# Decoder kernel: first pass with its chains reordered, three top-k rounds moved into it, and fewer dummy products ahead of it

### Which function is being tuned?

```python
# x, ctx: (32, 128, 128) float32; batch of 32 sequences, 128 tokens, width 128
x = x + self_attention(layernorm(x))         # one head, each row keeps its 32 largest scores
#   scores = q @ k.T / sqrt(128); top_k(scores, 32); softmax over those; @ v; @ Wo
x = x + cross_attention(layernorm(x), ctx)   # 16 heads of width 8
#   weights = softmax(Q @ K.T / sqrt(8)); weights @ V
x = x + routed_ffn(layernorm(x))             # each token to the expert of largest affinity, of 8
#   y = feats + relu(h @ w1[e] + b1[e]) @ w2[e] + b2[e]; out = alpha*y + (1-alpha)*feats
```

### What was edited?

On VectorE, the sum of attention output and input (`attention_sum`) is parted from its statistics (`attention_stats`) and the statistics of group 1 go behind two maxima; rounds 1 and 2 of top-k of group 2 go from ahead of the passes into pass 0, and round 3 goes to a later place in it; the softmax weights of group 2 go behind the first maxima of sequence 3, and the last maxima of sequence 3 go ahead of the sum of group 2. On TensorE and ScalarE, pass 0 gets its own order for the context and values of group 2, the normalised rows and queries of group 1, and the probabilities and attention of group 2. The dummy products ahead of `hmax_rows(0, 0)` go from 20 to 2, and the 6 in step 0 are gone.

```diff
--- before.py
+++ after.py
@@ -1100,12 +1100,18 @@
                                       ALU.mult, ALU.max).then_inc(s["probs_n_ready"], 1)
 
             def attention_added(e):
+                attention_sum(e)
+                attention_stats(e)
+
+            def attention_sum(e):
 
                 dve.wait_ge(s["attn_done"], e + 1)
                 if later(e, 1):
                     dve.wait_ge(s["x1_bv_ready"], e)
                     dve.wait_ge(s["xn2_ready"], G * e)
                 dve.tensor_tensor(x1[:, :], cross_bank[:, :], at(x_in, (e % 4) * GS, GS), ALU.add).then_inc(s["x1_ready"], 1)
+
+            def attention_stats(e):
                 norm_stats(dve, 1, x1, 0, e, "x1_ready", e + 1)
                 norm_moments(dve, 1, e)
 
@@ -1170,6 +1176,8 @@
                     self_maxima(e)
                 if has_c:
                     next_maxima(g, 0, 0)
+                if g == 0:
+                    topk(2, 1)
                 if routed_later(f - 1):
                     choose(dve, f - 1)
                     weigh(f - 1)
@@ -1179,8 +1187,8 @@
                 if has_f:
                     normalise(f, 3)
                 if g == 0:
-                    topk(2, 3)
-                if has_e:
+                    topk(2, 2)
+                if has_e and g > 0:
                     self_weights(e)
                 expert_bias(g, 0)
 
@@ -1191,16 +1199,22 @@
                 if routed_later(f - 1):
                     read_counts(f - 1)
 
+                if g == 0:
+                    topk(2, 3)
+
                 if has_c:
                     next_maxima(g, 1, 2)
                     normalise(g, 0)
+                if g == 0:
+                    self_weights(2)
+                    next_maxima(g, 2, 0)
                 if has_e:
                     attention_added(e)
                 if has_c and h + 1 < NG:
                     first_norm(h + 1)
                 expert_bias(g, 1)
 
-                if has_c:
+                if has_c and g > 0:
                     next_maxima(g, 2, 0)
                 if has_s:
                     topk(h, 0)
@@ -1271,11 +1285,10 @@
             for u in range(2, 4):
                 head_max(0, 0, u)
             hmax_split(0, 0)
-            attention_added(1)
-            topk(2, 1)
+            attention_sum(1)
             for u in range(2):
                 head_max(0, 1, u)
-            topk(2, 2)
+            attention_stats(1)
             passes(dve, run)
             normalise(NG - 1, 3)
             output_stats(NG - 1)
@@ -1421,17 +1434,13 @@
 
                 def step(n, before, after):
 
-                    scores_first = isinstance(g, int) and g == 0 and n == 0
                     g1, j1 = following(g, n // 2, 1)
                     if n % 2 == 1 and has_c and g1 < NG:
                         hmax_out(g1, j1)
-                    if not scores_first:
-                        before()
+                    before()
                     if has_c:
                         exps(g, n // 2, n % 2 * 2)
                         exps(g, n // 2, n % 2 * 2 + 1)
-                    if scores_first:
-                        before()
                     after()
                     batches = G * g + n // 2
                     if n % 2 == 0 and has_c and batches > 0:
@@ -1457,18 +1466,21 @@
                 def first_half():
 
                     if g == 0:
-                        step(0, lambda: xn2_out(1), lambda: (cross_queries(1), self_weights(2)))
-                        step(1, lambda: context(2), lambda: (keys(2), xn_out(3)))
-                        step(2, lambda: (values(2), queries(3)), lambda: probs_out(2))
+                        step(0, lambda: context(2), lambda: (keys(2), normed_x1(1), self_weights(2)))
+                        step(1, lambda: values(2), lambda: (xn2_out(1), xn_out(3)))
+                        step(2, lambda: (cross_queries(1), queries(3)), nothing)
+                        step(3, nothing, lambda: (scores_out(3), probs_out(2)))
+                        step(4, lambda: values_out(3), nothing)
+                        step(5, nothing, lambda: (normed_x1(2), normed_x()))
                     else:
                         step(0, lambda: context(e), lambda: (keys(e), self_weights(e)))
                         step(1, lambda: values(e), lambda: xn_out(h))
                         step(2, lambda: queries(h), lambda: probs_out(e))
+                        step(3, nothing, lambda: (scores_out(h), normed_feats()))
+                        step(4, lambda: values_out(h), lambda: feats_out(g - 1))
+                        step(5, lambda: normed_x1(e), normed_x)
 
                 first_half()
-                step(3, nothing, lambda: (scores_out(h), normed_feats()))
-                step(4, lambda: values_out(h), lambda: feats_out(g - 1))
-                step(5, lambda: normed_x1(e), normed_x)
                 step(6, nothing, lambda: xn2_out(e))
                 step(7, lambda: affinity_exp(g - 1), lambda: cross_queries(e))
 
@@ -1504,7 +1516,6 @@
                    .then_inc(s["first_masked"], 1)
             probs_out(1)
             hmax_out(0, 0)
-            normed_x1(1)
             passes(act, run)
             ffn_scalar(act, last_group_part)
 
@@ -1526,11 +1537,6 @@
 
                 for _ in range(n):
                     pe.matmul(s2_bank[:, 0:128], ident[:, :], ident[:, :], start=True, stop=True)
-
-            def keep_awake(n):
-
-                for _ in range(n):
-                    pe.matmul(pvt_bank[:, 2 * S:3 * S], ident[:, :], ident[:, :], start=True, stop=True)
 
             def natural(t, g, j, u):
 
@@ -1612,7 +1618,9 @@
                     pe.wait_ge(s["ctx_loaded"], 16 * (e + 1))
                     if e == 1:
                         pe.wait_ge(s["xv_ready"], 2)
-                    if later(e, 2):
+                    if e == 2:
+                        pe.wait_ge(s["x1_ready"], e)
+                    if later(e, 3):
                         pe.wait_ge(s["xq_ready"], e)
                     transposed(lambda b: ctx_in[:, b * S:(b + 1) * S], cross_bank, e, "consts_made", 5,
                                "ctx_transposed")
@@ -1642,8 +1650,8 @@
             def probs_rows(e):
                 if 0 <= e < NG:
                     pe.wait_ge(s["xv_ready"], 4 if e == 0 else 2 * (e + 1))
-                    if e == 1:
-                        pe.wait_ge(s["xq_ready"], 1)
+                    if 1 <= e < 3:
+                        pe.wait_ge(s["xq_ready"], e)
                     transposed(lambda b: probs_n[:, b * S:(b + 1) * S], cross_bank, e, "probs_n_ready", G * e + G,
                                "probs_transposed")
 
@@ -1686,6 +1694,8 @@
             def xn2_rows(e):
                 if 0 <= e < NG:
                     pe.wait_ge(s["x1_ready"], e + 1)
+                    if e == 1:
+                        pe.wait_ge(s["xv_ready"], 6)
                     if e >= 3:
                         pe.wait_ge(s["feats_t_ready"], e - 2)
                     transposed(lambda b: xn2[:, b * S:(b + 1) * S], cross_bank, e, "xn2_ready", G * (e + 1),
@@ -1763,8 +1769,6 @@
                         s2_shift(g, j, u + 1)
                     if u == 2 and has_c and G * g + j > 0:
                         attended_rows(*following(g, j, -1))
-                    if scores_first:
-                        keep_awake(6)
                     after()
                     if has_c and u == 2:
                         pv(g, j, 0)
@@ -1805,17 +1809,19 @@
                     pass
 
                 if g == 0:
-                    step(0, lambda: xn2_rows(1), lambda: cross_queries(1))
-                    step(1, lambda: context(2), lambda: (cross_keys(2), xn_rows(3)))
-                    step(2, lambda: (cross_values(2), queries(3)), lambda: probs_rows(2))
+                    step(0, lambda: context(2), lambda: cross_keys(2))
+                    step(1, lambda: cross_values(2), lambda: (xn2_rows(1), xn_rows(3)))
+                    step(2, lambda: (cross_queries(1), queries(3)), nothing)
+                    step(3, nothing, lambda: (self_scores(3), probs_rows(2)))
+                    step(4, lambda: (attention(2), self_values(3)), nothing)
                 else:
                     step(0, lambda: context(e), lambda: cross_keys(e))
                     step(1, lambda: cross_values(e), lambda: xn_rows(h))
                     expert_bias(0)
                     step(2, lambda: queries(h), lambda: (probs_rows(e), counts()))
-                step(3, lambda: attention(e), lambda: self_scores(h))
-                expert_bias(1)
-                step(4, lambda: self_values(h), lambda: feats_rows(f))
+                    step(3, lambda: attention(e), lambda: self_scores(h))
+                    expert_bias(1)
+                    step(4, lambda: self_values(h), lambda: feats_rows(f))
                 step(5, nothing, nothing)
                 expert_bias(2)
```

(2 more changed lines are left out.)

### What does the profiler show before the change?

The page is one execution under the profiler, slowest core; times in us unless marked ns, Lnnn a source line. Parts: engine busy times, 40 slices in busy tenths (PEclk is TensorE's granted clock), DMA queues, the critical chain, the costliest instruction groups (busy, mean ns, idle before and its releaser), DMA issues.

```text
span 410.8 us, 11655 instructions
## 1 busy us (share of the span) xinstructions
PE 356.7 (87%) x3567; PEld 254.5 (62%) x3567; DVE 301.4 (73%) x1226; ACT 235.7 (57%) x527; POOL 201.1 (49%) x356
## 2 busy tenths in 40 slices
PE   5988999799989999999998898988959788999980
PEld 4766746455545655555655555655648688999980
DVE  6799866978996997997798767547556566666660
ACT  1465455765965966867756754524526446677740
POOL 4788500401711591682591483751768564444441
PEclk9799999999999999999999999969988989999996
DMA  6112202242412232142111131000131245333310
GB/s 136 52 26 73 60 8 50 55 124 50 105 50 50 66 106 65 40 132 62 28 43 36 27 99 38 28 28 2 53 92 41 90 145 150 100 97 88 98 38 0
DMA packets 30157, 26.98 MB, mean 66 GB/s; under 512 B 5891, under 2 KB 25479, under 8 KB 30096
## 3 DMA queue, kind: packets, MB, share of 16 engines
q1 hardware_dynamic: 26016, 19.59, 18.8%
q0 software_dynamic: 2784, 6.37, 4.5%
q10 hardware_dynamic: 1296, 0.28, 0.5%
HBM read 14.73 MB, written 8.01 MB: 55 GB/s over the span
## 4 chain that ended last, share of the span: by engine, by line
PE 53%; DVE 28%; issue 9%; ACT 5%; DVEq 2%; POOL 1%; ACTq 0%; POOLq 0%
PE s_bank L1566 12%; DVE neg_hmax L999 9%; PE s_bank L421 6%; PE pvt_bank L435 4%; PE pvt_bank L1591 3%; DVE self_room L991 3%; PE self_bank L435 3%; PE cross_bank L1523 2%; PE self_bank L1799 2%; DVE best L985 2%; PE cross_bank L1628 2%; DVE stats L661 2%; PE cross_bank L1655 2%; PE self_bank L1523 2%; PE s_bank L1571 2%
## 5 line engine op out<-in xcount | busy, mean ns | idle before, releaser
L999 DVE TENSOR_REDUCE neg_hmax<-s_bank 128x4 f32<-128x512 f32 x128 | 82.3, 684 | 40.9 <-PE s_bank L1553 40.5
L1309 ACT ACTIVATE weights<-s_bank 128x512 f32<-128x512 f32 x128 | 69.2, 593 | 63.9 <-PE s_bank L1571 63.9
L1553 PE MATMUL s_bank<-k_room,q_room 32*128 32x512 f32 x256 | 87.5, 644 | 0.2 <-DVE neg_hmax L999 0.2
L1566 PE MATMUL s_bank<-q_room,k_room 32*128 32x512 f32 x256 | 76.7, 646 | 0.0
L507 POOL DMA_INDIRECT out<-x_in,k_room x39 | 37.9, 972 | 40.7 <-DVE x_in L469 39.4
L785 POOL TENSOR_TENSOR x<-x_bv,attended 128x128 f32<-128x128 f32 x32 | 14.5, 454 | 76.0 <-DVE attended L1026 75.8
L421 PE MATMUL s_bank<-k_room,self_room 128*128 128x128 f32 x312 | 43.6, 286 | 0.0
L454 DVE TENSOR_TENSOR q_room<-s_bank,b_cols 128x512 f32<-128x512 f32 x39 | 27.0, 692 | 21.5 <-PE s_bank L421 15.4
L1591 PE MATMUL pvt_bank<-weights,xv 128*32 128x128 f32 x1024 | 42.3, 285 | 0.0
L421 PEld LDWEIGHTS s_bank<-k_room,self_room 128*128 128x128 f32 x312 | 40.2, 201 | 0.0
L495 ACT ACTIVATE q_room<-q_room 128x512 f32<-128x512 f32 x39 | 24.6, 630 | 25.6 <-DVE q_room L454 24.3
(11 more groups left out here) (215 smaller groups left out, 744.2 us busy)
## 6 DMA issues: line engine op xcount, KB each, us to landing
k_room<-routed_rows SPq DMA_DIRECT2D x39, 130.0 KB, 2.1
w<-in_w SPq DMA_DIRECT2D x16, 256.0 KB, 3.8
x_in<-in_x SPq DMA_DIRECT2D x8, 256.0 KB, 3.1
ctx_in<-in_ctx SPq DMA_DIRECT2D x8, 256.0 KB, 2.8
k_room<-k_room SPq DMA_DIRECT2D x128, 16.0 KB
q_room<-q_room SPq DMA_DIRECT2D x112, 16.0 KB
routed_rows<-blank SPq DMA_DIRECT2D x9, 130.0 KB
out<-x_in,k_room POOLq DMA_INDIRECT x39, 2.3
```

Of the source, the lines that this page charges most:

```text
L999: dve.tensor_reduce(neg_hmax[:, first:first + 4], bank.rearrange("p (h k) -> p h k", k=S), AX.X, ALU.max, negate=True).then_inc(s["s1_max" ...
L1309: act.activation(weights[:, u, :], s2_bank[:, (u % 2) * GS:(u % 2 + 1) * GS], ACT.Exp, scale=HEAD_SCALE).then_inc(s["s2_exp"], 1)
L1553: pe.matmul(s1_bank[:, (u % 2) * GS:(u % 2 + 1) * GS], natural(q_nat, g, j, strip(u)), masked(k_masked, K_RING, g, j, strip(u)), start=Tru ...
L1566: pe.matmul(s2_bank[:, (u % 2) * GS:(u % 2 + 1) * GS], natural(k_nat, g, j, u), masked(q_masked, Q_RING, g, j, u), start=True, stop=False)
```

### How long did it take before?

| | |
|---|---|
| Median of 3 runs | 412.95 us (410.87 to 415.98) |
| Profiled execution, its own time | 412.54 us |
| Its span in the profile | 410.8 us |
| TensorE matmul busy | 356.7 us (87%) |
| VectorE busy | 301.4 us (73%) |
| ScalarE busy | 235.7 us (57%) |
| GpSimd busy | 201.1 us (49%) |
| Mean granted TensorE clock | 0.963 of full speed |
| Chain that ended last | TensorE 53%, VectorE 28%, issue 9%, ScalarE 5% |

### What was expected?

It took pass 0 as bound by VectorE and TensorE's order of score products. Gaps of about 10.5 us instead of 7.5 gave +3 us, cut to +2 for partial merging: 414.9 us, range 409.5 to 418.5.

### Did it help?

The edit cost 2.2% of the run time.

| | before | after |
|---|---|---|
| Median | 412.84 us (10 runs, 410.87 to 419.1) | 422.45 us (10 runs, 419.46 to 424.02) |
| Ratio | | 1.0218, 95% interval 1.0177 to 1.0259 |
| Profiled execution, its own time | 412.54 us | 422.89 us |
| Its span | 410.8 us | 421.0 us |
| TensorE, VectorE, ScalarE busy | 356.7, 301.4, 235.7 us | 362.9, 302.5, 236.6 us |

The kernel became slower by 9.6 us. The interval lies across the 2% line; the direction is clear.

The account below looks back on a forecast made before the run.

Parts of the forecast that it names:

- VectorE's work stays and only its gaps move: Pass 0, VectorE from 46 to 82.4 us: the work stays the same; the change moves it and its waits for score products.
- The head start of 3.3 us: Start of pass 0: the first transpose of the maxima can start near 46.2 instead of 49.5 us, 3.3 us earlier.
- Some 2.2 us behind ScalarE's copy of the second maxima: Pass 0: group 1's normalisation (1.65 us) and exponentials (1.27 us) precede the copy, holding `s1`; VectorE idles some 2.2 us.
- Some 3 us behind the two query projections: Pass 0, TensorE: the query projections of two groups both precede the next `s1`, some 3 us.
- VectorE's stall of 4.6 us behind the softmax weights: Pass 0, step 4: VectorE waits from near 69 us for transpose, copy, attention and values ahead of `s1`, 4.6 us.
- Gaps of about 10.5 us instead of 7.5: Pass 0, VectorE: the gaps add up to about 10.5 us with 0.8 at the start, against 7.5 before.
- all later passes keep that shift: +3 us, cut to +2: From pass 1: first maxima split near 85 instead of 82.4 us, shift kept; +3 us, cut to +2 as adjacent gaps partly merge.
- 4.63 us on the chain that went away: Ahead of and in pass 0: the dummies that go took 4.63 us of TensorE on the chain.

### Why was the prediction wrong in its size?

The prediction said 414.9 us, 409.5 to 418.5. The kernel took 422.45 us. The direction was right, the size was not: 2 us were foretold and 9.6 measured.

**Main cause.** The new order makes TensorE pause in the first pass (2.73 us at the longest, ahead of the transposes of the softmax weights), and TensorE runs at 1.2 GHz for three stretches, 56 to 60, 70 to 74 and 83 to 94 us, in which the kernel before ran at 2.4 GHz. With dummy products in five of those pauses and nothing else changed, all three stretches vanished, the second pass started 2.4 us late instead of 5.0 (and its second sequence 2.4 instead of 7.4), and the kernel took 418.57 us, 1.0098 times the kernel before (1.0054 to 1.0142), where the change stood at 1.0218 (1.0177 to 1.0259). So of the 7.4 us lost by the second sequence of pass 1, 5.0 are the clock's and 2.4 the order's, by one profiled execution of each. The starts of a pass are read from the transpose of its first row maxima. The runs bear the clock's part out: the mean granted clock was 0.943 over twelve runs of the changed kernel and 0.955 over ten with the pauses filled.

Clock and stall together account for the loss. With the pauses filled and nothing that waits for the softmax weights ahead of the score products, the kernel took 414.17 us, 0.999 times the kernel before (0.994 to 1.0041); on the same chip the changed kernel took 422.48 us, 1.0178 times (1.010 to 1.0257). The change at its best was level with the kernel before; no run was shown to be faster.

**VectorE's work stays and only its gaps move: right.** Busy time went from 301.4 to 302.5 us. Its waits for score products from 46 to 82 us grew from 7.6 to 12.6 us, and that is the 5.0 us by which the second pass started late.

**The head start of 3.3 us: right, and worth little.** The first transpose of the maxima started at 46.35 instead of 49.52 us, and the time was lost again before the second pass.

**Some 2.2 us behind ScalarE's copy of the second maxima: right in size.** The gaps there were 0.73 and 1.38 us, 2.1 together; only the second waited for the copy, which stood behind ScalarE's normalisation and exponentials as foretold.

**Some 3 us behind the two query projections: too much, and near the measured value by luck.** It measured 3.66 us, with the slow clock in it. With the pauses filled and the clock full it was 1.73 us, and the gap ahead of it 2.85, some 0.6 of which are the fillers'; so at full clock it is about 2.4 us (an estimate from these gaps).

**VectorE's stall of 4.6 us behind the softmax weights, while transposes, attention and values precede its score products: right.** It measured 4.64 us at full clock and 5.97 us as the change has it. Taking it away, by putting those pieces behind the score products of that step, with the pauses filled, brought the start of the second pass from 84.76 to 81.16 us. Moving attention and values alone, with the transposes of the probabilities left ahead, only shortened the gap to 4.32 us, with the clock at 1.2 GHz; that kernel took 417.36 us (ratio 1.0045, 0.9995 to 1.0095), and the transposes of its second pass still started at 86.20 us.

**Gaps of about 10.5 us instead of 7.5: right at full clock.** With the pauses filled they were 10.0 against 7.6 us, and as the change has it 12.6.

**The step that failed** is the last of the sum: "all later passes keep that shift: +3 us, cut to +2". It priced every product at the durations of the kernel before, which were all taken at 2.4 GHz. The prediction named VectorE's stall, but not that TensorE too would stand idle there, and it counted the dummies only as 4.63 us on the chain that went away; what pauses do to the clock of the work behind them was left out, a term put at nothing. It measured 5.0 us by the second sequence of the second pass. Four transposes took 1.09 us instead of 0.66 behind the stall, and the shift did not stay as it was but went on growing, from 5.0 to 7.4 us, at the turn to the second pass, where TensorE ran at 1.2 GHz from 83 to 94 us and its products stand in the same order as before. The gaps did not merge either, for which the 3 us had been cut to 2: at full clock they grew by 2.4 us and the pass started 2.4 us late.

The Trainium skill, "TensorE: Matmul & The Clock Gate", section "A second HAM failure mode: psum-queue depth-cycling", tells of a bf16 kernel in which TensorE idled briefly and often between its groups of products, and its clock swung between the two levels. This case's traces agree in kind: the first fall, at 56 us, came behind pauses of only 0.56 and 1.00 us. By that rule the change would have been forecast slower by more than its stalls alone.

**What of the dummies.** Having fewer of them ahead of the pass is not by itself what made the change slow. With the 20 dummy products ahead of the first transpose and the 6 in the first step put back into the changed kernel, it took 427.47 us (1.0265 times the kernel before, 1.0095 to 1.0435): the clock held up to 71 us and fell at the stall. The cut does matter in the old order: with the dummies cut and nothing else it took 420.0 us (ratio 1.010, 0.9984 to 1.0216), not shown to be slower by the time, but its trace has 1.2 GHz from 51 to 65 us, around a pause of 2.39 us, and a second pass 4.0 us late. Another stretch, from 44 to 48 us, begins ahead of the edit, so not all of the 4.0 us are the cut's. The dummies, where they stood, did not guard the new order. In each of these kernels what counted was whether TensorE had something to do at the place where it would wait.

**What stays open.** About 2 us of the 9.6 arise behind 226 us, where the lag goes from 7.5 to between 9 and 12 us. Stretches at 1.2 GHz stand at 233 to 238 and 257 to 262 us in the changed kernel on both chips, and in the kernel before at 268 to 275 us; with attention and values moved behind the score products the first two were absent. No run isolated what sets them. The pauses of the first pass were filled all together, so which of them brings on which stretch is not shown. With the pauses filled and the stall in place the stretch that begins at 83 us was absent; with the stall gone too it came back, shorter (83 to 87 us).

### What carries over to other kernels?

Price a new order in two parts: the waits that instructions taken in order bring (2.4 us here), and what pauses of TensorE do to the price of the products behind them (5.0 us here), which the durations of a trace at full clock don't contain. Where a piece that waits for a long chain on another engine stands ahead of products that feed the busiest engine, put the products first; all that waits must go behind them, not only its last link. Dummy products belong where TensorE would pause, and are judged by the granted clock behind that place and not by the time that they take.

### What did the runs show of the hardware that was not expected?

- Short pauses can go before a fall. The clock fell to 1.2 GHz at 56 us, though TensorE had been busy for 3.44 of the 4 us from 50 to 54 us and its pauses were 0.56 and 1.00 us. With dummy products in the pauses of the pass it stayed at 2.4 GHz.
- A pause or the busy time alone does not tell it. With the pauses filled, TensorE was busy for only 2.37 us of the 4 from 82 to 86 us and the clock stayed at 1.00 there and behind it; without the stall it was busy for 2.36 us of the 4 from 78 to 82 us, and the clock fell at 83 us. The kernel before was busy for 3.01 us of the 4 from 54 to 58 us, with a pause of 0.77 us, and kept 1.00.
- The places mostly repeat from chip to chip: 56 to 60, 70 to 74 and 83 to 94 us on one, 56 to 59, 70 to 73 and 83 to 93 us on the other. They are not fixed by the order of the products alone: in a kernel whose products differ only behind 71 us, the clock fell at 48.5 us and was back at 52 us.
